# Late bias loads, four score units in flight, and a second attention normalised on ScalarE with its mask in the minimum

## The edit

Prologue: the weights `w_in` are loaded after the small vectors, and the two router biases are added by VectorE shortly before the router needs them; the split of the shared weights on ScalarE moves behind the first unit; keys are turned once both key tiles are there, and ScalarE makes the variance plus epsilon. First half: each of four banks holds the two score tiles of one unit, three units are made ahead, and ScalarE copies the transposed probabilities of every fourth unit. Second attention: scores are made negated and without the mask's matmul; one VectorE instruction adds the mask (+1e38 above the diagonal), writes the scores back and takes the minimum; ScalarE scales the probabilities, which VectorE did before, and TensorE's transposes wait for all four rows of the head.

```diff
-MASKED = -1e38
+MASKED = 1e38
+HIGHEST = 3e38
+SCORES_AHEAD = 3
-GU_HIGH_AT = [1, 3, 5, 7]
-KEYS_LATE_AT = [8, 9, 10, 11]
-QUERIES_LATE_AT = 12
+GU_HIGH_AT = [2, 4, 6, 8]
+KEYS_LATE_AT = [9, 10, 11, 12]
+QUERIES_LATE_AT = 13
...
+def masked_minimum(dve, scores, causal, least):
+    n = scores.shape[1]
+    return dve.tensor_tensor_reduce(out=scores, in0=scores, in1=causal[:, S - n:S], scale=1.0, scalar=HIGHEST,
+                                    op0=ALU.add, op1=ALU.min, accum_out=least)
...
+        if n < H0:
+            return bank[n % 4][:, P_AT[k]:P_AT[k + 1]]
         return bank[2 * (n % 2 if n <= PAIRS_UNTIL else 0) + k][:]
+
+    def a_scores_free(n, k):
+        if n < H0:
+            return a_tile(n - 4, 1)
+        return a_tile(n - 2 if n <= PAIRS_UNTIL else n - 1, k)
+
+    def a_copier(n):
+        return n >= ACT_COPIES or n % 4 == 3
...
-        sp.dma_start(w_in[:], a_wqkv).then_inc(a_w_loaded, 16)
         sp.dma_start(a_b_in[:], a_bqkv).then_inc(a_b_loaded, 16)
         sp.dma_start(rope_in[:], a_rope).then_inc(a_rope_loaded, 16)
         sp.dma_start(scales[:], to_all(a_scales)).then_inc(a_rope_loaded, 16)
+        sp.dma_start(w_in[:], a_wqkv).then_inc(a_w_loaded, 16)
...
-        b_high_shared(act)
...
-        dve.wait_ge(rbias_loaded, 32)
-        chain.step(dve.tensor_tensor(rbias[:, 0, :], rbias[:, 0, :], rbias[:, 1, :], ALU.add))
...
-        if ACT_COPIES <= n - 1 < SHARED_AT[0]:
+        if 0 <= n - 1 < SHARED_AT[0] and a_copier(n - 1):
             a_copy_pT(act, n - 1)
...
-        pe.wait_ge(qk_ready, 4 * p + 3)
+        pe.wait_ge(qk_ready, 4 * p + 2)
...
+            if n == 0:
+                b_high_shared(act)
...
+                if n == SHARED_AT[u] - 1 and u == 0:
+                    dve.wait_ge(rbias_loaded, 32)
+                    chain.step(dve.tensor_tensor(rbias[:, 0, :], rbias[:, 0, :], rbias[:, 1, :], ALU.add))
+                    chain.done()
...
-        a_scores(pe, 0)
+        for n in range(SCORES_AHEAD):
+            a_scores(pe, n)
         for n in range(N_SLOTS):
-            if n < PAIRS_UNTIL:
+            if n + SCORES_AHEAD < H0:
+                a_scores(pe, n + SCORES_AHEAD)
+            if H0 <= n + 1 <= PAIRS_UNTIL:
                 a_scores(pe, n + 1)
...
-                               scale=SCALE1 if j == 1 else 1.0).then_inc((first_raw if first else qk_raw)[j], 1)
+                               scale=-SCALE1 if j == 1 else 1.0).then_inc((first_raw if first else qk_raw)[j], 1)
...
-                act.activation(c_probs[:, h % 2, P_AT[i]:P_AT[i + 1]], c_ps_s[i % 2][:, 0:TRI[i]], ACT.Exp,
+                act.activation(c_probs[:, h % 2, P_AT[i]:P_AT[i + 1]], c_ps_s[i % 2][:, 0:TRI[i]], ACT.Exp, scale=-1.0,
                                bias=c_nmax[:, h % 2, i:i + 1], accum_out=c_sums[:, h % 2, i:i + 1]).then_inc(c_exp_ready, 1)
+
+        def normalize(h, i):
+            if c_real(h):
+                act.wait_ge(c_inverted, c_row(h, i))
+                pr = c_probs[:, h % 2, P_AT[i]:P_AT[i + 1]]
+                act.activation(pr, pr, ACT.Copy, scale=c_rsum[:, h % 2, i:i + 1]).then_inc(c_probs_ready, 1)
...
             high_pT(s - 5, 3)
+            for i in range(NT):
+                normalize(s - 4, i)
...
-                dve.tensor_reduce(c_nmax[:, h % 2, i:i + 1], c_ps_s[i % 2][:, 0:TRI[i]], AX.X, ALU.max,
-                                  negate=True).then_inc(c_max_ready, 1)
+                masked_minimum(dve, c_ps_s[i % 2][:, 0:TRI[i]], causal, c_nmax[:, h % 2, i:i + 1]).then_inc(c_max_ready, 1)
...
-        def normalize(h, i):
-            if c_real(h):
-                chain.done(inverted[h, i])
-                pr = c_probs[:, h % 2, P_AT[i]:P_AT[i + 1]]
-                dve.tensor_scalar(pr, pr, c_rsum[:, h % 2, i:i + 1], None, ALU.mult).then_inc(c_probs_ready[i], 1)
...
             low_pT(s - 2, 2)
+            invert(s - 1, 2)
+            invert(s - 1, 3)
...
             pe.matmul(c_ps_s[i % 2][:, 0:TRI[i]], qkT[:, h % 2, 1, i * P:(i + 1) * P],
-                      qkT[:, h % 2, 0, 0:TRI[i]], start=True, stop=False)
-            pe.matmul(c_ps_s[i % 2][:, i * P:TRI[i]], ident_b[:], causal[:], start=False,
-                      stop=True).then_inc(c_scores_ps, 1)
+                      qkT[:, h % 2, 0, 0:TRI[i]], start=True, stop=True).then_inc(c_scores_ps, 1)
...
-            for i in range(j, NT):
-                pe.wait_ge(c_probs_ready[i], h + 1)
+            pe.wait_ge(c_probs_ready, c_row(h, NT - 1))
```

More of the change, by code:

```diff
@@ L243, in normalized, with make_identity @@
     return dve.tensor_tensor(dst, v, over_experts(r["rsum"][:], r["tiles"]), ALU.mult)
-def make_identity(pool, chain, m):
+def make_identity(pool, chain, m, one=1.0):
     chain.step(pool.memset(m, 0.0))
     chain.done()
-    chain.step(pool.affine_select(out=m, in_=m, compare_op=ALU.not_equal, fill=1.0, base=0,
+    chain.step(pool.affine_select(out=m, in_=m, compare_op=ALU.not_equal, fill=one, base=0,
                                   pattern=[[-1, P]], channel_multiplier=1))
@@ L255, in make_causal @@
     chain.done()
-    chain.step(pool.affine_select(out=m, in_=m, compare_op=ALU.is_ge, fill=MASKED, base=0,
+    last = m[:, S - P:S]
+    chain.step(pool.affine_select(out=last, in_=last, compare_op=ALU.is_ge, fill=MASKED, base=0,
                                   pattern=[[-1, P]], channel_multiplier=1))
+def masked_minimum(dve, scores, causal, least):
+    n = scores.shape[1]
+    return dve.tensor_tensor_reduce(out=scores, in0=scores, in1=causal[:, S - n:S], scale=1.0, scalar=HIGHEST,
+                                    op0=ALU.add, op1=ALU.min, accum_out=least)
 def make_before(pool, chain, m):
@@ L291, in preln_stack @@
     ident_h = keep("ident_h", [P, P], F16)
-    ident_b = keep("ident_b", [P, P], BF16)
-    causal = keep("causal", [P, P], BF16)
+    minus_ident = keep("minus_ident", [P, P], BF16)
+    causal = keep("causal", [P, S], BF16)
     before = keep("before", [P, E, E], F32)
@@ L380, in preln_stack @@
     rs_std = sb("a_rs_std", [P, NT * (H0 + G0)], F32)
+    rs_var = sb("a_rs_var", [P, NT * (H0 + G0)], F32)
     exp_first = sb("a_exp_first", [P, 1], F32)
@@ L404, in preln_stack @@
     kT = sb("a_kT", [P, G0, S], F16)
-    a_nmax = sb("a_nmax", [P, 2, 2], F32)
+    a_nmax = sb("a_nmax", [P, 4, 2], F32)
     a_rsum = sb("a_rsum", [P, 2, H0], F32)
@@ L564, in a_pool @@
         pool.memset(b16[:, QK0:QKV0].rearrange("p (g d) -> p g d", d=VW0)[:, :, HD0:VW0], 1.0).then_inc(b16_ready, 1)
-        make_identity(pool, chain, ident_b[:])
+        make_identity(pool, chain, minus_ident[:], -1.0)
         make_causal(pool, chain, causal[:])
@@ L586, in a_pool @@
             padded_keys(pool, t).then_inc(qk_ready, 1)
+        for t in range(2, NT):
             padded_queries(pool, t).then_inc(qk_ready, 1)
@@ L647, in a_scalar @@
         act.activation(rs_std[:], ms[:], ACT.Sqrt, scale=1.0 / HD0, bias=eps[:, 1:2]).then_inc(rs_std_ready, 1)
+        act.activation(rs_var[:], ms[:], ACT.Identity, scale=1.0 / HD0, bias=eps[:, 1:2]).then_inc(rs_std_ready, 1)
         act.activation(exp_first[:], eps[:, 0:1], ACT.Exp)
@@ L667, in a_scalar_unit @@
             if a_real(n):
-                act.wait_ge(a_max_ready, a_tile(n, k))
+                act.wait_ge(a_max_ready, a_tile(n, 1 if n < H0 else k))
                 if k == 0 and n >= 2:
@@ L672, in a_scalar_unit @@
                                a_ps_s(n, k)[:, 0:TRI[2 * u + k]], ACT.Exp,
-                               bias=a_nmax[:, n % 2, k:k + 1]).then_inc(a_probs_ready, 1)
-        if ACT_COPIES <= n - 1 < SHARED_AT[0]:
+                               bias=a_nmax[:, n % 4, k:k + 1]).then_inc(a_probs_ready, 1)
+        if 0 <= n - 1 < SHARED_AT[0] and a_copier(n - 1):
             a_copy_pT(act, n - 1)
@@ L738, in a_vector @@
         chain.step(dve.reciprocal(rs[:], rs_std[:]))
-        chain.step(dve.tensor_scalar(ms[:], ms[:], 1.0 / HD0, RMS_EPS, ALU.mult, ALU.add))
         chain.done()
-        rsqrt_newton(dve, chain, rs[:], ms[:], rs_sq[:])
+        dve.wait_ge(rs_std_ready, 2)
+        rsqrt_newton(dve, chain, rs[:], rs_var[:], rs_sq[:])
         dve.wait_ge(pads_cleared, 1)
@@ L745, in a_vector @@
             padded_keys(dve, t).then_inc(qk_ready, 1)
+        for t in range(2):
             padded_queries(dve, t).then_inc(qk_ready, 1)
@@ L760, in a_vector_unit @@
                 between()
-                if n - 2 < ACT_COPIES:
+                if n >= H0 and not a_copier(n - 2):
                     a_copy_pT(dve, n - 2)
             if a_real(n):
-                dve.wait_ge(a_scores_ps, a_tile(n, k))
-                dve.tensor_reduce(a_nmax[:, n % 2, k:k + 1], a_ps_s(n, k)[:, 0:TRI[2 * u + k]], AX.X, ALU.max,
+                dve.wait_ge(a_scores_ps, a_tile(n, 1 if n < H0 else k))
+                dve.tensor_reduce(a_nmax[:, n % 4, k:k + 1], a_ps_s(n, k)[:, 0:TRI[2 * u + k]], AX.X, ALU.max,
                                   negate=True).then_inc(a_max_ready, 1)
```

(29 more changed lines are left out.)

## What the kernel has to compute

```python
x = x + L0_attn(layernorm(x))   # 16 heads of 16, 4 key groups, RMS norm and rotary on q and k, float16, causal
x = x + L0_ffn(layernorm(x))    # shared expert + top 2 of 8 experts; logits = x @ Wr + br + rb
x = x + L1_attn(layernorm(x))   # 16 heads of 128, float32
x = x + L1_ffn(layernorm(x))    # top 2 of 8 experts, gelu

# L1_attn, per head, T = 512
scores = jnp.einsum('bqnd,bknd->bnqk', Q, K) / math.sqrt(d_head)   # Q and K rotated
scores = jnp.where(causal[None, None], scores, -jnp.inf)
probs = jax.nn.softmax(scores, axis=-1)
z = jnp.einsum('bnqk,bknd->bqnd', probs, V)
out = jnp.einsum('bqnd,ndm->bqm', z, W_O) + b_O
```

## Baseline

| what | value |
|---|---|
| time, median of 3 runs | 382.79 us (382.42 to 385.87) |
| the profiled execution's own time | 386.09 us |
| its span, slowest core | 384.4 us |
| busy: PE, DVE, ACT, POOL | 343.7, 311.6, 222.1, 155.8 us |
| chain that ended last | PE 65%, DVE 18%, ACT 7%, issue 5%, DMA 3% |
| scaling of the second attention's probabilities, L1580, DVE | 64 instructions, 806 ns mean |
| maxima of the second attention, L1568, DVE | 64 instructions, 482 ns mean |
| copy of its transposed probabilities, L1492, ACT | 64 instructions, 434 ns mean |
| exponentials of the first attention, L671, ACT | 64 instructions, 530 ns mean |

### Profiler output for the unedited kernel

The page is one execution under the profiler, slowest core; times in us unless marked ns, Lnnn a source line. Parts: engine busy times, 40 slices in busy tenths (PEclk is TensorE's granted clock), DMA queues, the critical chain, the costliest instruction groups (busy, mean ns, idle before and its releaser), DMA issues.

```text
span 384.4 us, 7064 instructions; the slowest of 8 cores (376.2 to 384.4 us)
## 1 busy us (share of the span) xinstructions
PE 343.7 (89%) x2362; PEld 281.1 (73%) x2362; DVE 311.6 (81%) x787; ACT 222.1 (58%) x486; POOL 155.8 (41%) x141
## 2 busy tenths in 40 slices
PE   6487768799898998779999999999999999988996
PEld 2145436588788998657788888888888888774895
DVE  5478974776748657896999999999999999937876
ACT  3379877697334324355665567666656656742841
POOL 5059404065105102341655454555445427340534
PEclk9889997999999999986999999999999999999989
DMA  4899500000000000262543121444322122000001
GB/s 106 304 302 305 141 2 0 3 0 3 2 0 2 1 2 2 52 176 101 167 107 112 28 56 29 111 109 109 82 60 55 29 55 56 1 2 1 2 0 57
DMA packets 11880, 26.24 MB, mean 68 GB/s; under 512 B 2490, under 2 KB 3652, under 8 KB 11716
## 3 DMA queue, kind: packets, MB, share of 16 engines
q1 hardware_dynamic: 11844, 25.78, 23.6%
HBM read 17.39 MB, written 0.52 MB: 47 GB/s over the span
## 4 chain that ended last, share of the span: by engine, by line
PE 65%; DVE 18%; ACT 7%; issue 5%; DMA 3%; SPq 1%; DVEq 0%; ACTq 0%
PE bank L1646 9%; PE bank L1714 9%; PE bank L1744 8%; PE bank L1685 6%; PE bank L1764 6%; PE bank L1235 5%; PE bank L1731 5%; PE bank L2083 3%; PE bank L2062 3%; DMA rbias<-in_b 3%; PE bank L1263 3%; DVE a_nmax L765 2%; DVE c_probs L1580 2%; ACT a_probs L671 2%; PE bank L805 2%
## 5 line engine op out<-in xcount | busy, mean ns | idle before, releaser
L1436 POOL TENSOR_TENSOR c_turn<-c_raw,cosT 128x512 f32<-128x512 f32 (+2 forms) x34 | 42.5, 1252 | 93.6 <-ACT c_raw L1467 91.6
L1394 POOL TENSOR_TENSOR c_w_lo<-c_w_raw,c_high 128x512 fp32r<-128x512 f32 x32 | 47.4, 1488 | 23.4 <-ACT c_high L1388 23.4
L1580 DVE TENSOR_SCALAR c_probs<-c_probs,c_rsum 128x128 f32<-128x128 f32 (+1 forms) x64 | 50.1, 806 | 0.0
L1467 ACT ACTIVATE c_raw<-bank,c_bias 128x512 f32<-128x512 f32 (+2 forms) x34 | 22.6, 665 | 44.0 <-PE bank L1646 44.0
L1714 PE MATMUL bank<-c_qkT 128*128 128x128 f32 (+3 forms) x128 | 44.8, 459 | 1.9 <-DVE c_qkT L1555 1.5
L1744 PE MATMUL bank<-c_pT,c_v 128*128 128x512 f32 (+2 forms) x192 | 44.8, 344 | 0.2 <-DVE c_zT L1591 0.2
L1646 PE MATMUL bank<-c_xT,c_high 128*128 128x512 f32 (+2 forms) x144 | 42.3, 379 | 0.5 <-issue 0.5
L1484 ACT ACTIVATE c_probs<-bank,c_nmax 128x128 f32<-128x128 f32 (+1 forms) x64 | 33.6, 529 | 10.7 <-DVE c_nmax L1568 9.4
L671 ACT ACTIVATE a_probs<-bank,a_nmax 128x128 f16<-128x128 f32 (+1 forms) x64 | 31.5, 530 | 11.6 <-DVE a_nmax L765 11.1
L1235 PE MATMUL bank<-b_gu_hi,b_xT 128*128 128x352 f32 x128 | 35.1, 332 | 2.1 <-DVE b_hid L1093 1.8
L1492 ACT ACTIVATE c_pT<-bank 128x512 fp32r<-128x512 f32 (+1 forms) x64 | 27.8, 434 | 11.0 <-PE bank L1731 11.0
(11 more groups left out here) (264 smaller groups left out, 903.7 us busy)
## 6 DMA issues: line engine op xcount, KB each, us to landing
c_cross<-c_raw SPq DMA_DIRECT2D x60, 128.0 KB, 2.3
c_w_raw<-in_c SPq DMA_DIRECT2D x1, 4096.0 KB, 33.4
c_w_raw<-in_c SPq DMA_DIRECT2D x4, 1024.0 KB, 5.1
b_gu_raw<-in_b SPq DMA_DIRECT2D x2, 1408.0 KB, 16.9
b_dn_raw<-in_b SPq DMA_DIRECT2D x1, 1664.0 KB, 20.8
d_up_raw<-in_d SPq DMA_DIRECT2D x4, 256.0 KB, 3.0
d_dn_raw<-in_d SPq DMA_DIRECT2D x4, 256.0 KB, 3.2
xres<-x SPq DMA_DIRECT2D x4, 128.0 KB, 2.8
```

The source lines that it names most:

```text
L1394: pool.tensor_tensor(head_low(h)[:, cols], head_raw(h)[:, cols], head_high(h)[:, cols].bitcast(F32), ALU.subtract).then_inc(w_lo, 1)
L1436: pool.tensor_tensor(turn[:, j, cols], raw[:, h % 2, j, cols], cosT[:, cols], ALU.mult).then_inc((first_cos if first else qk_cos)[j], 1)
L1580: dve.tensor_scalar(pr, pr, c_rsum[:, h % 2, i:i + 1], None, ALU.mult).then_inc(c_probs_ready[i], 1)
```

## On the chip

The kernel now needs 1.1% less time.

| | before | after |
|---|---|---|
| time, median of 4 runs each | 383.47 us | 379.20 us (378.72 to 380.00) |
| ratio after / before, 95% interval | | 0.989 (0.986 to 0.993) |
| the profiled execution's own time, its span | 386.09, 384.4 us | 379.37, 377.7 us |
| span of the median core of the profiled execution | 379.9 us | 375.6 us |

The account below looks back on a forecast made before the run. The prologue was taken as bound by VectorE's wait for router biases, the first half by ScalarE, the second attention by TensorE. The terms summed as 382.8 - 4.7 - 1.0 - 4.5 = 372.6 us, range 367.5 to 378.

Parts of the forecast that it names:

- The prologue, forecast at 4.7 us less: Prologue: loading and adding the router biases later takes VectorE's 4.89 us wait off the path to first scores; 4.7 us less.
- The first half, forecast at 1.0 us less: First half of first attention: more units in flight hide hand-overs, but ScalarE's own work leaves about 1 us to win.
- The second attention, forecast at 4.5 us less: Second attention: TensorE alone bounds it; dropping the mask's matmuls saves perhaps 0.28 us a head, 4.5 us over sixteen heads.
- buys nothing directly: Second attention: VectorE is as busy as TensorE but doesn't end last, so taking the normalisation from it gains nothing directly.
- The feared slowdown: Second attention: transposes awaiting four rows, or the joined minimum, stretch heads from 11.2 to 11.8 us; 386.7 us, called unlikely.

## Looking back

### Why the prediction was wrong

**What moved the time.** The change gave 4.3 us. The gain is the mask in the second attention, which no longer costs TensorE matmuls: with the mask's matmuls and VectorE's plain maximum put back, and the probabilities still scaled on ScalarE, that stage took 198.3 us instead of 193.1 and the kernel 386.1 us instead of 379.2. The kernel before with the second attention's change alone was 5.2 us faster. Against it stands a first half of the first attention that became 3.0 us longer (22.1 us instead of 19.1), above all because ScalarE, nearly full there, was given copies and a weight split. The prologue gave nothing. These add up to 2.2 us less, not 4.3; no stage was found for the other 2 us. The interval of the gain is 2.5 to 5.6 us, and the kernel before had medians of 383.5, 382.5 and 382.0 us in three sets of runs. The forecast range, 367.5 to 378 us, lay below the 379.2 us measured.

**The prologue, forecast at 4.7 us less: 0.** This is the step that failed first and most. The prediction took a wait of 4.89 us of VectorE for the router biases for the kernel's, when it was one core's. The page is that of the slowest core, and that core was slowest by 1.5 us because this load landed late on it. The other seven waited 0.15 to 3.59 us, and the first scores came at 20.3 us in the median core, not at 25.2. And the prediction allowed 0.2 us for the load of the first attention's weights, which moved behind three small ones. ScalarE's conversion of the weights began at 8.2 to 11.3 us rather than at 7.0 to 8.7, so the wait for the biases became one for the weights. The first scores came at 20.5 us in the median core after the change. Two kernels that differ in the prologue and the first half, both with the changed second attention, took 377.1 us (new prologue, old first half) and 377.3 us (both old). With the weights loaded first and the biases still late, the first scores came at 19.8 us.

**The first half, forecast at 1.0 us less: 3.0 us more.** The prediction saw that ScalarE was nearly full, 17.84 of 20 us, and that it would get copies too; it still counted on a gain. Its stretch, 20 to 40 us on the slowest core, even began 5.2 us before that core's first scores (25.2 us): within the half itself ScalarE was busy for 17.8 of 19.1 us. It should have charged the engine that was full with what was added to it: 4 copies of 0.49 us and a split of 0.80 us, which before was made while ScalarE waited for the keys. With the copies back on VectorE the stretch took 19.6 us, with the split put back as well 19.3, and with two units in flight and everything else of this half as before 19.1. So four units in flight, which were to hide the hand-overs between engines, won nothing: with ScalarE's work as before, their order took 0.2 us more than two units. The rest is the clock. After the change every core was granted half clock, 1.2 GHz, for 3.4 us or more in this stretch, before none; on three cores that kept the full clock, 2.4 GHz, in a kernel with the same first half and the weights loaded first, the half took 21.3 us, so this costs some 0.8 us of the median core's 22.1. Why the clock falls isn't settled: TensorE was busy for 15.0 of 19.1 us before, at full clock, and on one core after for 15.0 of 21.7 us, with 3.4 us at half; but one of the three cores at full clock had it busy for only 14.1 of 21.3 us. The Trainium skill, TensorE: Matmul & The Clock Gate, section "What's actually happening", puts the clock down to how busy TensorE has recently been. These runs neither confirm nor refute that: the busy share over the whole stretch, 66% on a core at full clock and 69% on one that lost 3.4 us, doesn't tell the cores apart.

**The second attention, forecast at 4.5 us less: 7.4 in the median core.** The mechanism was right: TensorE sets the head, and every steady head fell from 11.21 to 10.82 us. The term was mis-sized at 0.28 us a head for sixteen heads; it measured 0.39: 0.24 us for the four masks, 0.11 for the scores, whose matmuls now run without another weight between them, and 0.05 for the product behind them. But only twelve intervals between heads gained it in full, 4.7 us; the ends of the stage gave 0.5 us more, so the mask is worth 5.2 us in all. That the forecast 4.5 us came so near is in part luck: too little a head, for too many heads. That moving the scaling off VectorE "buys nothing directly" was right for the steady heads, and over the whole stage once cores with the same clock are compared (198.2 us before, 198.3 with the scaling moved and the mask still a matmul). But it gained 1.6 us at the start of the stage, where VectorE was on the chain, and lost 1.6 us at its end, where the scalings stand before the last copies in ScalarE's order. The further 2 us of the median core went with stretches below the full clock (6.8 to 20 us) that the kernel before had on six cores in that execution, which was slower (386.09 us) than any of the four timed runs; the times of whole kernels don't show them, for the second attention's change alone gained 5.2 us. That the change is their cause isn't shown.

**The feared slowdown didn't come.** The prediction held it possible that a head stretches from 11.2 to 11.8 us. The transposes wait for all four rows on ScalarE, which scales at 558 ns each and not 434, and yet the steady head of 10.82 us shows no wait: ScalarE is busy for 16.6 of 20 us. ScalarE's scalings were seen to delay TensorE only at the stage's end, in the 1.6 us told above.

**Why VectorE's scaling was so dear.** It took 806 ns on average. In the steady heads the widest, of 512 columns, took 475 ns, but those of 256 and 384 columns took 1,198 and 1,459 ns (before, 210 to 310 us of the slowest core; busy us, mean ns of one):

```profile
L1580 DVE TENSOR_SCALAR c_probs<-c_probs,c_rsum 128x384 f32<-128x384 f32 x9 | 13.1, 1459 | 0.0
L1580 DVE TENSOR_SCALAR c_probs<-c_probs,c_rsum 128x256 f32<-128x256 f32 x9 | 10.8, 1198 | 0.0
L1580 DVE TENSOR_SCALAR c_probs<-c_probs,c_rsum 128x512 f32<-128x512 f32 x9 | 4.3, 475 | 0.0
```

The difference is what GpSimd did meanwhile. On the eight cores before, the 16 scalings of 384 columns during which GpSimd was idle took 408 to 419 ns, and the 105 that ran beside a GpSimd instruction for 0.4 us or more took 1,453 ns in the median. The 109 of 512 columns with GpSimd idle took 472 to 486 ns, the 19 beside it 1,479 ns or more. The Trainium skill, SBUF — State Buffer, section "Who interferes with whom", says that such a scaling in SBUF can take a pair of ports that VectorE shares with GpSimd, which one of them then holds for the whole instruction, while ScalarE waits for neither. The trace agrees: on ScalarE the same scalings took 400 to 722 ns by width, and those of 384 columns 604 to 614 ns on one core, with GpSimd idle or not.

### What to carry to other kernels

Before a wait is priced from the page, read the same instruction on every core: the page shows the slowest core, and here that core was slow because of the very wait that stood out on it (4.89 us, against 1.01 us in the median core). Moving one load forward or back moves the wait to another: here from the biases to the weights. Work added to an engine that is busy for 17.8 of 19.1 us is to be charged nearly in full (here 1.7 of 1.96 us of copies), whatever else the change hides; what was done in its idle time before is not free once moved (here 0.3 of 0.8 us). A stage's gain between two profiled executions holds what the clock did in each: 7.4 us here, of which whole kernels showed 5.2. Where one engine's chain is full, even instructions of 0.06 us count, with what they keep the neighbours from overlapping: here 0.24 us of masks were worth 0.39 us a head.

### What the runs showed of the hardware that was not expected

- Loads land at very different times on the cores of one execution: the wait for the same two bias rows was 0.15 to 4.89 us, and that for the weights 1.21 to 4.50 us when they were issued behind three small loads.
- ScalarE scales 512 columns from SBUF to SBUF in 717 ns and copies as many from PSUM in 589 ns (128 columns: 402 and 268 ns).
- The time of a VectorE scaling from SBUF to SBUF hangs on what GpSimd does beside it: 408 to 419 ns for 384 columns with GpSimd idle, 1,453 ns in the median beside it.
- VectorE's add-and-minimum over 512 columns of PSUM with a bfloat16 mask from SBUF took 726 ns and 138 ns more to read out the minimum, against 681 ns for the plain maximum; with the scalings gone it had room for that.
- With the scalings gone VectorE's rotary sum of two SBUF operands became longer in the steady heads, 1,155 ns instead of 687 ns, and its product with the sines 1,113 instead of 1,016 ns, while GpSimd's own product went from 1,290 to 1,404 ns. On the slowest core after, the nine sums that ran beside a GpSimd instruction took 1,662 to 1,672 ns and the other ten 691 to 693 ns. The steady heads' chain of waits is TensorE's alone, so this cost nothing there.
